# First chunk of each expert layer turned by TensorE instead of by transfers, with half blocks in place of filler products

### What does this kernel compute?

```python
x = x + 0.5 * ffn(layernorm(x))      # "layer 0" of the kernel's ffn
x = x + attention(layernorm(x))      # causal, one head of 256
x = x + 0.5 * ffn(layernorm(x))      # "layer 1"

def ffn(x):                          # 8 experts, each picks its 2048 best tokens of 16384
    xn = x * rsqrt(mean(x * x) + EPS) * norm_weight
    probs = softmax(xn @ router_w.T + router_b)
    gates, idx = top_k(probs.T, T // 8)
    xe = xn[idx]
    h = gelu(einsum('ech,efh->ecf', xe, fc1_w) + fc1_b)      # 256 -> 1024
    ye = einsum('ecf,ehf->ech', h, fc2_w) + fc2_b            # 1024 -> 256
    out = zeros.at[idx].add(ye * gates)
    return out / max(gate_sums, 1e-9)
```

### What was edited?

The first chunk of each layer is no longer turned by four transfers. TensorE turns each row block with four products against a float16 identity (`turn_first`), and ScalarE (blocks 0 to 2) or VectorE (block 3) copies it from the accumulator to `xt` (`first_out`). The 20 filler products are gone. The first three blocks of fc1 are made in two halves of 256 columns: the left halves once row blocks 0 and 1 are in `xt`, the right halves when all four are. VectorE splits both weight parts before the second `tiles`, which is itself split in two, and `choice_2` and the third `count_slots` change places; the third `pick` of TensorE comes after the halves.

```diff
@@ sync
                 w1_in(E0)
                 w2_in(E0)
-                columns(N0)
                 columns(N0 + 1)
@@ helpers
+        TURNED = (1, 4, 5, 1)
+        def first_turned(t):
+            return bank(TURNED[t]).bitcast(F16)[:, 0:2 * KD * P].rearrange("p (h k s) -> p h k s", h=2, k=KD)
+        def first_columns(t):
+            return xt[:, 0, :, :, t * P:(t + 1) * P]
@@ scalar
+                def first_out(t):
+                    act.wait_ge(s_fx, TG * layer + t + 1)
+                    copy(first_columns(t), first_turned(t)).then_inc(s_xt[0], 16)
...
-                rows_hi(N0)
+                rows_hi(N0, 0, 2)
+                first_out(0)
+                rows_hi(N0, 2, 3)
+                first_out(1)
+                rows_hi(N0, 3, TG)
+                first_out(2)
@@ vector
+                def first_out(t):
+                    dve.wait_ge(s_fx, TG * layer + t + 1)
+                    dve.tensor_copy(first_columns(t), first_turned(t)).then_inc(s_xt[0], 16)
...
                 w1_lo(E0, 0)
-                tiles(0, E0, 1, NC)
+                w1_lo(E0, 1)
+                tiles(0, E0, 1, 2)
+                rows_lo(N0, 0, 1)
                 count_slots(0, E0, 1)
-                rows_lo(N0, 0, 2)
-                w1_lo(E0, 1)
+                rows_lo(N0, 1, 2)
+                tiles(0, E0, 2, NC)
                 rows_lo(N0, 2, TG)
+                first_out(3)
                 b2_rows(E0)
                 choice_1(layer)
+                choice_2(layer)
                 count_slots(0, E0, 2)
-                choice_2(layer)
@@ tensor
-                def warm_up():
-                    pe.wait_ge(s_w1, KD * E0 + 1)
-                    pe.wait_ge(s_xsl, TG * N0 + 2)
-                    for i in range(WARM):
-                        pe.matmul(bank(1), w1_h[:, E0 % 2, 0, 0:P], w1_h[:, E0 % 2, 0, 0:4 * P], start=True, stop=True)
-                for q in range(3):
-                    pick(E0, q)
-                warm_up()
+                HALVED, HALF = 3, S // 2
+                def turn_first(t):
+                    pe.wait_ge(s_xsl, TG * N0 + t + 1)
+                    if t == 3:
+                        pe.wait_ge(s_xt[0], 16 * TG * (N0 // 2) + 16)
+                    for h in range(2):
+                        for k in range(KD):
+                            last = pe.transpose(first_turned(t)[:, h, k, :], xs[:, t, h, k * P:(k + 1) * P], ident_h[:, :])
+                    last.then_inc(s_fx, 1)
+                def half_fc1(f, side):
+                    cols = slice(side * HALF, (side + 1) * HALF)
+                    if (f, side) == (0, 0):
+                        pe.wait_ge(s_xt[0], 16 * TG * (N0 // 2) + 32)
+                        pe.wait_ge(s_w1, KD * (E0 + 1))
+                    if (f, side) == (0, 1):
+                        pe.wait_ge(s_xt[0], 16 * TG * (N0 // 2 + 1))
+                    if side == 0:
+                        wait(pe, s_gelu, KF * N0 + (-1, 0, -2)[f])
+                    for k in range(KD):
+                        last = split3(bank(FC1[f])[:, cols], (w1_h[:, E0 % 2, k, f * P:(f + 1) * P], w1_l[:, E0 % 2, k, f * P:(f + 1) * P]),
+                                      (xt[:, 0, 0, k, cols], xt[:, 0, 1, k, cols]), k == 0, k == KD - 1)
+                    if side == 1:
+                        last.then_inc(s_h, 1)
+                pick(E0, 0)
+                pick(E0, 1)
+                turn_first(0)
+                turn_first(1)
+                half_fc1(0, 0)
+                turn_first(2)
+                half_fc1(1, 0)
+                turn_first(3)
+                half_fc1(2, 0)
+                for f in range(HALVED):
+                    half_fc1(f, 1)
+                pick(E0, 2)
...
-                        if m < LAST:
-                            fc1(n, 2 * t)
-                            fc1(n, 2 * t + 1)
+                        for f in (2 * t, 2 * t + 1):
+                            if m < LAST and (m > 0 or f >= HALVED):
+                                fc1(n, f)
```

More of the change, by code:

```diff
@@ L110, in macaron @@
         ident_b = sb("ident_b", [P, P], BF16)
+        ident_h = sb("ident_h", [P, P], F16)
         causal = sb("causal", [P, P], BF16)
@@ L284, in macaron @@
         s_xt = [sem("s_xt0"), sem("s_xt1")]
-        s_xsh, s_xsl = sem("s_xsh"), sem("s_xsl")
+        s_xsh, s_xsl, s_fx = sem("s_xsh"), sem("s_xsl"), sem("s_fx")
         s_h, s_gelu, s_hh, s_hl = sem("s_h"), sem("s_gelu"), sem("s_hh"), sem("s_hl")
@@ L326, in macaron @@
         DEPTH = 6
-        WARM = 20
         EARLY = 3
@@ L476, in _ @@
             pool.memset(ident_b[:, :], 0.0)
+            pool.memset(ident_h[:, :], 0.0)
             pool.memset(causal[:, :], 0.0)
@@ L485, in _ @@
             steps.link(pool.iota(part_i[:, :], pattern=[[0, 1]], base=0, channel_multiplier=1))
-            for m in (ident, ident_b):
+            for m in (ident, ident_b, ident_h):
                 pool.affine_select(out=m[:, :], in_=m[:, :], compare_op=ALU.not_equal, fill=1.0, base=0,
@@ L754, in ffn, with rows_hi @@
                 LAST = NC * NE
-                def rows_hi(n):
+                def rows_hi(n, t0=0, t1=TG):
                     if n > N0:
@@ L759, in rows_hi @@
                     wait(act, s_xt[(n - 1) % 2], 16 * TG * ((n - 1) // 2 + 1) if n > 0 else 0)
-                    for t in range(TG):
+                    for t in range(t0, t1):
                         if n == N0:
```

### Where does the old version spend its time?

One profiled execution on the slowest core, in us unless ns is written; L12 is line 12 of the kernel. 1 busy time (PEld: TensorE's weight loads), 2 busy tenths in 40 slices (PEclk: granted clock), 3 DMA queues, 4 the chain that ended last, 5 costly groups with the idle time before them and its releaser, 6 DMA issues. The chain is left out here.

```text
span 2130.6 us, 40935 instructions
## 1 busy us (share of the span) xinstructions
PE 1916.2 (90%) x14780; PEld 1344.8 (63%) x14780; DVE 1400.1 (66%) x3900; ACT 1436.2 (67%) x2801; POOL 1211.8 (57%) x1366
## 2 busy tenths in 40 slices
PE   4743899999999999899999999428999999999997
PEld 4641566666666666667777777315666666666665
DVE  6978865555555554378888888788655555555542
ACT  6965567666666666568888887546676666666763
POOL 4302477676776767634444443124776767676765
PEclk8655999999999999999999999759999999999999
DMA  8885466565565545445555564213664746555543
GB/s 292 311 277 174 102 114 110 88 127 89 103 115 97 98 75 80 79 128 157 155 159 150 147 158 123 92 32 100 117 109 88 129 85 110 105 103 92 84 71 40
DMA packets 354059, 259.03 MB, mean 122 GB/s; under 512 B 229440, under 2 KB 333120, under 8 KB 353600
## 3 DMA queue, kind: packets, MB, share of 16 engines
q1 hardware_dynamic: 296512, 189.12, 33.0%
q0 software_dynamic: 57344, 67.29, 21.8%
HBM read 121.03 MB, written 101.71 MB: 105 GB/s over the span
## 5 line engine op out<-in xcount | busy, mean ns | idle before, releaser
L1183 DVE SCALAR_TENSOR_TENSOR hid_l<-hf,hid_h 128x512 f16<-128x512 f32 x512 | 355.2, 698 | 437.0 <-ACT hid_h L666 433.7
L1372 PE MATMUL ps<-w_h,hid_h 128*128 128x256 f16 x2048 | 558.4, 273 | 0.0
L1373 PE MATMUL ps<-w_l,hid_h 128*128 128x256 f16 x2048 | 558.4, 273 | 0.0
L1374 PE MATMUL ps<-w_h,hid_l 128*128 128x256 f16 x2048 | 558.4, 273 | 0.0
L771 ACT ACTIVATE hf<-ps,b 128x512 f32<-128x512 f32 x512 | 346.8, 677 | 97.5 <-PE ps L1374 92.5
L560 POOL DMA_INDIRECT xe<-z_d,tok x256 | 269.9, 1054 | 226.1 <-issue 225.4
L1373 PE MATMUL ps<-xt,w_h 128*128 128x512 f16 x1024 | 390.3, 381 | 0.0
L1372 PE MATMUL ps<-xt,w_h 128*128 128x512 f16 x1024 | 390.3, 381 | 0.0
L1374 PE MATMUL ps<-xt,w_l 128*128 128x512 f16 x1024 | 390.1, 381 | 0.0
L666 ACT ACTIVATE ys<-yb,weight 128x256 f32<-128x256 f32 x256 | 128.0, 506 | 340.0 <-DVE yb L1201 332.6
L666 ACT ACTIVATE hid_h<-hf 128x512 f16<-128x512 f32 x512 | 322.4, 630 | 16.2
(11 more groups left out here) (282 smaller groups left out, 3744.4 us busy)
## 6 DMA issues: line engine op xcount, KB each, us to landing
w_st<-fc_t SPq DMA_DIRECT2D x32, 1024.0 KB, 6.4
xin<-x SPq DMA_DIRECT2D x32, 512.0 KB, 5.4
z_d<-zz SPq DMA_DIRECT2D x32, 512.0 KB, 3.9
xa<-x_d SPq DMA_DIRECT2D x32, 512.0 KB, 4.5
out<-x SPq DMA_DIRECT2D x32, 512.0 KB, 5.3
z_d<-z SPq DMA_DIRECT2D x32, 512.0 KB, 6.1
xe<-z_d,tok POOLq DMA_INDIRECT x256, 3.2
xt<-xs SPq DMA_TRANSPOSE x256
```

Of the source, the lines that this page charges most:

```text
L1183: dve.scalar_tensor_tensor(hid_l[:, n % 2, f, :], hf[:, f % HF, :], HS, hid_h[:, n % 2, f, :], ALU.mult, ALU.subtract).then_inc(s_hl, 1)
L1372: pe.matmul(dst, lh, rh, start=first, stop=False)
L1373: pe.matmul(dst, lh, rl, start=False, stop=False)
L1374: return pe.matmul(dst, ll, rh, start=False, stop=last)
```

### How long did it take before?

| what | value |
|---|---|
| time, median of 3 runs | 2131.15 us (2130.44 to 2132.11) |
| the profiled execution's own time | 2132.34 us |
| its span in the trace | 2130.6 us |
| PE (TensorE products) busy | 1916.2 us, 90% |
| DVE (VectorE) busy | 1400.1 us, 66% |
| ACT (ScalarE) busy | 1436.2 us, 67% |
| POOL (GpSimd) busy | 1211.8 us, 57% |
| granted TensorE clock, mean of the span | 0.937 |

### What happened to the run time?

Change in run time: +0.46%.

The changed kernel takes 2141.95 us (2139.29 to 2145.32) against 2132.26 us for the kernel before in the same comparison, a ratio of 1.0046 with an interval of 1.0035 to 1.0057. The profiled execution took 2142.01 us, with a span of 2140.0 us. The forecast was 2135.5 us and its range ended at 2140.

The account below looks back on a forecast made before the run. VectorE was taken to bound each layer's start; 1 to 2.3 us wait, 0.6 copy, up to 0.5 pick, less 0.5 and 0.3, made about 2.2 us per layer, 4.4 in all: 2135.5 us, range 2130.5 to 2140.

Parts of the forecast that it names:

- The reading of the bottleneck: Start of each feed-forward layer: VectorE, not TensorE, is the limit, so finishing first-chunk products 1 to 2 us earlier moves nothing.
- The delay of VectorE: Start of each layer: waits, copy and pick less time given back make VectorE about 2.2 us later per layer.
- the copy: VectorE's added copy of the fourth turned block in each layer's first chunk, put at 0.5 to 0.7 us.
- the wait for the block: VectorE waits 1 to 2.3 us per layer for TensorE to turn the fourth block, possibly behind a left half.
- VectorE's shorter waits elsewhere: Time given back per layer: 0.5 us of VectorE's idle time and perhaps 0.3 us of a quicker gather.
- The third pick: TensorE's third pick, now behind the half blocks, adds up to 0.5 us per layer.
- a shift that only shifts: After each layer's start TensorE is busy without gaps, so the delay, 4.4 us over two layers, stays to the end.
- The other side's case: Turned block reaches VectorE at once, gather lands sooner, VectorE's chain ends a little earlier: 2129.5 us; no separate chance given.

### Why the delay was foreseen and the half of the loss behind it was not

**The main cause.** The changed kernel is slower because VectorE, which sets the pace at the start of each expert layer, now waits for TensorE at two places: for the fourth turned block, which it copies itself, and for a pick that TensorE makes behind six half blocks. Its chain of work, from the first token numbers to the counts (`per_expert`) from which TensorE adds up the limits of the other experts, ends 2.31 us later in layer 0 and 1.51 us later in layer 1. TensorE, which has finished the first chunk by then, idles 5.5 us and not 1.9 us, and its granted clock falls from 1.00 to 0.50, from 2.4 to 1.2 GHz. The second chunk then starts at the low clock, which costs another 2.58 and 2.29 us: TensorE's products from the end of the wait to the first fc2 product take 5.64 and 5.35 us, and took 3.05 us. That is 3.8 us of delay and 4.9 us of clock, 8.7 us of the 9.7 us measured. With both of VectorE's waits taken out and all else of the change kept, the kernel took 2133.68 us against 2132.03 us of the kernel before, which can't be told apart (ratio 1.0008, 0.9998 to 1.0018).

**The reading of the bottleneck held.** The prediction said that VectorE and not TensorE sets the end of this stage, so that having the first chunk's products ready sooner brings nothing. The last product of the three halved blocks started at 209.40 us, 13.7 us after the first gather; in the kernel before the last of those blocks' 18 products started at 210.99 us, 15.9 us after it. No time came of those 2 us. The first chunk ended 1.3 us earlier, and that only lengthened TensorE's wait: of the 3.6 us by which it grew in layer 0, 2.3 us are VectorE's delay and 1.3 us this earlier end. With the kernel before and 3.4 us of added comparisons on VectorE, the time was 2141.31 us, as slow as the changed kernel.

**The delay of VectorE was about right.** The prediction put it at 2.2 us per layer; it was 2.31 and 1.51 us. Of its terms, the copy was put at 0.5 to 0.7 us and took 0.42 us, and the wait for the block at 1 to 2.3 us and took 2.85 us. The transposing products stood behind a left half, which ran at half the clock, as the prediction feared; but ahead of that half stood also the end of the first left half and the turning of the third block, which it didn't count. That the sum came out near is partly luck. The two waits for TensorE were 3.41 us in layer 0, where the prediction allowed 2.8 us at most, and VectorE's shorter waits elsewhere gave back 1.45 us (2.64 us of them in the kernel before, 1.19 us in the changed one), where it counted 0.8 us.

**The third pick was mis-sized as a term.** The prediction gave it up to 0.5 us more, and 0.56 and 0.22 us is what the trace of the changed kernel shows. But that small number hid a second limit as large as the first. With the copy moved to ScalarE alone, the wait for the pick was 3.52 us and the kernel took 2142.22 us; with the pick moved alone, the wait for the block was 3.28 us and it took 2141.36 us. Only both together gave the time back. A page of the Trainium skill, "TensorE: Matmul & The Clock Gate" in its section on the array's architectural detail, states that the queues of ScalarE and VectorE are strictly first in, first out. The trace with the copy moved agrees: during those 3.52 us the four `w2_lo` operations, 2.49 us of work that needed nothing of TensorE, stood behind the waiting `count_slots`.

**The step that failed: a shift that only shifts.** The prediction said that TensorE is busy without gaps afterwards, so that the delay stays to the end as it is, 4.4 us in all. The delay did stay: by the first gather of layer 1 the changed kernel was 5.7 us behind, 0.6 us of which lie ahead of layer 0's first gather. But TensorE isn't without gaps. It waits once more, 31 us on, for 3.87 us, and above all it waits at the end of VectorE's chain itself. A VectorE that ends later makes TensorE wait longer, and the sum had no term for what that wait does to the clock: the fallen clock was put at nothing, without a reason. With 22 filler products placed in the wait and VectorE as late as ever, the clock held and the kernel took 2137.69 us, 5.5 us over before, where the changed kernel was 9.7 us over. The missing term of the sum is thus some 4 us by the medians and 4.9 us by the traces; with it, 4.4 us would have become 9.3 us, and 9.7 us was measured. A late VectorE is enough for it: in the kernel before with added comparisons, the products behind the wait took 5.95 and 5.94 us, and not 3.05 us. The same page of the Trainium skill, in its section "HAM oscillation — how this bites in real kernels", states that a long enough wait between groups of products throttles TensorE, so that the next group starts at the low clock. The trace agrees: after 5.49 us of waiting, the windows from 222.5 to 226.5 us show the clock at 0.50.

**The other side's case did not occur.** It had the turned block reach VectorE at once and the chain end earlier. The block came 2.85 us late in both layers.

### What carries over to other kernels?

When a change hands an engine that sets the pace a new input from another engine, look for every place in its queue that waits on that engine, not only the first. A wait of 0.56 us behind one of 2.85 us can be a full limit of its own, and it shows its size only when the first is gone. Price an added wait of TensorE twice: its length, and the products after it at half the clock (here 2.3 to 2.9 us each time). If the wait can't be removed, filler products in it may buy back the second price (here 4.2 of the 9.7 us, of which up to 0.9 us may have come from elsewhere). An engine that finishes earlier ahead of a wait isn't free either, as it makes that wait longer.

### What did the runs show of the hardware?

The clock did not follow the last wait's length alone. Between the first two chunks it held after 1.85 and 1.86 us (the kernel before) and fell with every wait of 4.47 us and more. It also fell with the wait of 3.85 to 4.23 us for the second expert's `tile_of`, in every kernel, the one before included. With both waits of VectorE taken out, TensorE waited 2.33 us in layer 0 and 2.32 us in layer 1. The clock stayed at 1.00 in the first and fell to 0.50 in the second, where it came down only after the products had started again. What told these two apart was not tried. The stretch at half the clock isn't always equally long either: behind the `tile_of` wait of 3.86 us it was shorter with VectorE held up than in the kernel before, which was worth 1.2 and 1.5 us.

VectorE copied the 128x512 float16 block out of the accumulator in 0.42 us, ScalarE such a block in 0.58 to 0.60 us; the move of that copy to ScalarE cost nothing that could be seen.
